# A transformer block kernel on eight cores: the two sequences of a core at 40 slots' distance instead of 4

## The chip, the cores and the metric

The kernel runs on the 8 cores of one Trainium2 chip, two dies of four cores. Each core works on its own share of the batch, and no core waits for another. The metric is the device time of the slowest core in microseconds (us). One execution was profiled: its rows show what each engine did on the slowest core. The engines are TensorE (PE; its weight loads are PEld), VectorE (DVE), ScalarE (ACT), GpSimd (POOL) and SyncE (SP), which here only starts DMAs.

## What is computed

The reference takes 16 sequences of 512 tokens with 128 features and applies four layers, each with a layer norm and a residual:

```python
x = x + attn_a(layernorm(x))   # returns xn + softmax(causal(q k / 8)) v Wo; 16 heads of 64
x = x + moe(layernorm(x))      # 8 experts, each 128 -> 128; the two best by gate, mixed
x = x + attn_b(layernorm(x))   # 16 heads of 8, scores times exp(-alpha |i - j|), not causal
x = x + moe(layernorm(x))      # the same weights as the first
```

Everything is float32 at the edges. The products that need the precision are made of two fp32r halves of each operand, so that one product is three matmuls (hi·hi, hi·lo, lo·hi; `products_of_parts`, L952 to L956).

## The kernel before

A core has two sequences, called lanes 0 and 1. Each lane has all its buffers of its own, four PSUM banks among them: three (`R`) that take scores and turned probabilities in turn, and one (`O`) for everything else. A sequence is cut into four tiles of 128 tokens.

**The slots.** The work of a lane is written as a list of 196 slots, the same for every engine, and every engine goes through the slots in order, in each first lane 0's part and then lane 1's. There is no other scheduling: an engine that waits in one lane's part holds the other lane's part behind it. The function `run` inside `hybrid_kernel` (one call at the end of each engine's block) does this:

```python
for k in range(HEAD_SLOTS[A]):
    for l in LANES:
        head_a(l, k)
for t in range(LANE_SLOTS + OFFSET * (SEQS - 1)):
    for l in LANES:
        slot(l, t - OFFSET * l)
```

The stages of a lane, in its own slots, are:

- before the slots, `head_a`: eight steps of both lanes together, with the layer norm of the input, the fused Wq·Wk weights and the first queries
- slots 0 to 67, **units of attention A** (`step_a`): 64 units (16 heads by 4 tiles of queries, 1 to 4 tiles of keys, since it is causal)
- slots 68 to 91, **tail A** (`tail_a`, `mixture`): the last values product, the projection (L1102), the residual and layer norm, the gate, the experts, the mixture
- slots 92 to 103, **head B** (`head_b`): a layer norm, queries, keys and values of attention B
- slots 104 to 171, **units of attention B** (`step_b`): 64 units (4 quads of 4 heads by 4 tiles), each with all 512 keys
- slots 172 to 195, **tail B** (`tail_b`, `mixture`): turning the heads back, projection (L1169), residual, layer norm, experts, mixture, store.

**A unit of A** goes through the engines over four slots. In slot n: TensorE makes the scores of unit n (three matmuls, 128 to 512 columns, L954 to L956) once ScalarE has copied unit n-4 out of its turned bank, and then turns the probabilities of unit n-3 (1 to 4 transposes, L1086); for that it waits until VectorE has read the scores of unit n-1 and GpSimd has scaled unit n-3. VectorE takes the reciprocal of unit n-2's sum (L800) and adds the causal mask to unit n with its row maximum (L809). ScalarE copies the turned unit n-4 (L533) and takes the exponential of unit n-1 (L541). GpSimd scales unit n-2 (L406). Besides this, TensorE makes a query (three matmuls of 512 columns) in slots with n%4 = 0, values (`values_a`) in two of 16 slots, and the product of a pair's probabilities with the values (L1058, 16 instructions) in slots with n%8 = 6.

**A unit of B** is alike: TensorE makes the scores with one matmul of 512 columns (L1140) once ScalarE has finished unit n-4, then turns unit n-3 (4 transposes, L1151) after VectorE has finished unit n-1 and GpSimd unit n-3. VectorE multiplies by the decay and takes the maximum of unit n-1 (L863), GpSimd subtracts it (L415), ScalarE takes the exponential while it copies the turned unit out (L568). The product with the values (L1115, 32 instructions) stands in slots with (n-3)%8 = 1. GpSimd also pads keys (`pad_keys`, L396), four per quad.

**The layer norm** of a tail is a chain: residual and statistics on VectorE (L819 or L873, L686, L691, L694) in its step 6, a power on GpSimd (L371) in step 7, normalising on VectorE (L700) in step 8, turning on TensorE (L962) in step 9, copying and splitting in step 10, the gate's logits in step 11. The choice of experts is 16 dependent small VectorE operations in steps 12 to 16 (`choose_experts`), the last four products are scaled by ScalarE (L595, 16 instructions) from step 18 on, while VectorE mixes the first four (L777).

**The DMAs of SP** inside the slots bring q and k of attention B into stacked form (`stack`, L344): 16 of 128 KB for a lane, four for each quad. SP goes through them in the order of `OFFSET * l + STACK_AT[g]`, and then through the stores of both lanes.

Of the kernel before, what the change touches and what calls it, by code (L numbers as in the profile page):

```python
# [60 lines left out]
GATE_STEPS = 15  # L61


OFFSET = 4
LAG = [3, 3]
P_SLOTS = [4, 4]
RAW_LANE = 1
# [38 lines left out]
def hybrid_kernel(nc, x, wq_t, wk_t, wv, wo, bwq_t, bbq, bwk_t, bbk, bwv_t, bbv, bwo_t, bbo, alpha,  # L106
# [5 lines left out]
    with ctx:  # L112
# [168 lines left out]
        def run(head_a, unit_a, tail_a, head_b, unit_b, tail_b):  # L281
            def slot(l, t):

                if 0 <= t < TAIL_A_AT:
                    unit_a(l, t)
                elif TAIL_A_AT <= t < HEAD_B_AT:
                    tail_a(l, t - TAIL_A_AT)
                elif HEAD_B_AT <= t < UNITS_B_AT:
                    head_b(l, t - HEAD_B_AT)
                elif UNITS_B_AT <= t < TAIL_B_AT:  # L290
                    unit_b(l, t - UNITS_B_AT)
                elif TAIL_B_AT <= t < LANE_SLOTS:
                    tail_b(l, t - TAIL_B_AT)
# [9 lines that stand above are left out]
        @block.sync  # L303
        def _(sp):
# [27 lines left out]
            def stack(l, g):  # L332

                feats = slice(ROW * g, ROW * g + ROW)
                if g == 0:

                    sp.wait_ge(halves_ready[l], 2)
                if g >= 2:

                    sp.wait_ge(k_padded[l], QUAD * (g - 1))  # L340
                k_place = QUADS + g % 2
                for r in range(REPS):
                    rows, q_half, k_half = slice(ROW * r, ROW * r + ROW), r // 2, 2 + r % 2
                    sp.dma_start(parts[l][rows, g:k_place + 1:k_place - g, :].bitcast(f32),  # L344
                                 qk_parts[l][feats, q_half:k_half + 1:k_half - q_half, :]).then_inc(stacked[l][g], 16)


            for _, l, g in sorted((OFFSET * l + STACK_AT[g], l, g) for l in LANES for g in range(QUADS)):
                stack(l, g)
# [924 lines left out]
```

## Time and profile before

| | |
|---|---|
| median of 2 runs | 426.16 us (425.69 to 426.62) |
| the profiled execution, its own time | 426.05 us |
| span of its slowest core, first to last instruction | 423.8 us |
| spans of the 8 cores | 420.6 to 423.8 us |
| mean granted TensorE clock of the cores | 0.975 to 0.983 |
| busy of the span | PE 92%, PEld 74%, ACT 63%, DVE 59%, POOL 46% |

The execution's own time is 2.25 us longer than the span. Busy time of PE holds the modelled ends of its matmuls: they overlap, so that the distance between two starts says more than a duration. A granted clock of 1.00 is 2.4 GHz, one of 0.50 is 1.2 GHz.

### The profile page before, as it was taken

The page shows a single profiled execution, that of the slowest core. Times are in us where ns is not written, and L with a number is a line of the kernel's source. Part 1 is how long each engine was busy: PE and PEld are TensorE (multiplying, and loading weights), DVE is VectorE, ACT ScalarE, POOL GpSimd, SP SyncE. Part 2 cuts the span into 40 slices and gives each one's busy share as a digit, 9 for nine tenths or more (in the row PEclk, how much of TensorE's full clock was granted, in tenths as well). Part 3 has the DMA queues.
Part 4 walks back from the last instruction along what each step waited for, and adds up shares of the span by engine and source line. Part 5 has one row for each costly group of instructions (what it writes and reads, how often), then busy time and mean ns, then how long its engine had stood idle before and what let it go on. Part 6 is the DMA issues. An engine that isn't in the chain of part 4 may idle for free.

```text
span 423.8 us, 9013 instructions; the slowest of 8 cores (420.6 to 423.8 us)
## 1 busy us (share of the span) xinstructions
PE 389.4 (92%) x2884; PEld 311.7 (74%) x2884; DVE 251.3 (59%) x985; ACT 268.2 (63%) x692; POOL 195.6 (46%) x315
## 2 busy tenths in 40 slices
PE   2599999999999999999899757999999999996996
PEld 2469786878787878776888635887787877864885
DVE  1857654644554455430368776877686776834684
ACT  1259987988888888883036432676565665662264
POOL 1615443433443344441000339999798797740000
PEclk9999999999999999999999996999999999998699
DMA  6610000000000000000000027212000000000001
GB/s 184 190 41 2 2 0 2 2 1 0 2 2 1 3 2 0 2 1 2 2 0 2 1 61 174 65 37 66 2 3 2 1 3 1 2 2 2 1 2 50
DMA packets 10990, 9.68 MB, mean 23 GB/s; under 512 B 2336, under 2 KB 8384, under 8 KB 10944
## 3 DMA queue, kind: packets, MB, share of 16 engines
q1 hardware_dynamic: 9744, 8.32, 7.8%
q10 hardware_dynamic: 1200, 0.79, 0.7%
q8 instruction: 24, 0.39, 0.4%
q14 instruction: 22, 0.18, 0.1%
HBM read 4.38 MB, written 0.52 MB: 12 GB/s over the span
## 4 chain that ended last, share of the span: by engine, by line
PE 79%; DVE 7%; issue 5%; ACT 3%; DMA 2%; POOL 2%; SPq 0%; DVEq 0%; POOLq 0%; ACTq 0%
PE R L1151 14%; PE O L1058 8%; PE R L1140 8%; PE R L1086 7%; PE O L1115 7%; PE R L954 6%; PE R L955 5%; PE R L956 5%; PE O L954 3%; PE O L955 3%; PE O L956 3%; PE O L1102 3%; PE O L992 2%; DMA tokens<-in 2%; DVE tokens L700 2%
## 5 line engine op out<-in xcount | busy, mean ns | idle before, releaser
L406 POOL TENSOR_SCALAR units<-units,inverse_sum 128x128 f32<-128x128 f32 (+3 forms) x128 | 67.7, 532 | 108.0 <-DVE inverse_sum L800 107.1
L809 DVE CUSTOM_DVE_ANT_0 units<-R,causal 128x128 f32<-128x128 f32 (+3 forms) x128 | 61.9, 484 | 78.4 <-issue 74.4
L568 ACT ACTIVATE probs_t<-R 128x512 f32<-128x512 f32 x128 | 75.4, 600 | 52.0 <-PE R L1151 46.4
L863 DVE CUSTOM_DVE_ANT_0 units<-R,decay 128x512 f32<-128x512 f32 x128 | 85.7, 691 | 34.7 <-issue 29.7
L415 POOL TENSOR_SCALAR units<-units,max_b 128x512 f32<-128x512 f32 x128 | 87.2, 698 | 16.5 <-DVE max_b L863 16.2
L1151 PE MATMUL R<-ident,units 128*128 128x128 f32 x512 | 78.0, 276 | 1.8 <-DVE max_b L863 1.8
L541 ACT ACTIVATE units<-units,neg_max 128x128 f32<-128x128 f32 (+3 forms) x128 | 73.0, 571 | 8.3 <-DVE neg_max L809 8.0
L1151 PEld LDWEIGHTS R<-ident,units 128*128 128x128 f32 x512 | 63.4, 142 | 12.6 <-issue 5.0
L1140 PE MATMUL R<-k_pad,parts 128*128 128x512 f32 x128 | 62.1, 492 | 4.2 <-POOL k_pad L396 4.2
L533 ACT ACTIVATE probs_t<-R 128x128 f32<-128x128 f32 (+3 forms) x128 | 55.9, 441 | 5.7 <-PE R L1086 5.7
L1086 PE MATMUL R<-ident,units 128*128 128x128 f32 x320 | 56.5, 275 | 1.5 <-POOL units L406 0.9
L954 PE MATMUL R<-parts 128*128 128x128 f32 (+3 forms) x128 | 46.6, 364 | 0.0
L1086 PEld LDWEIGHTS R<-ident,units 128*128 128x128 f32 x320 | 38.0, 140 | 6.0 <-POOL units L406 3.0
L956 PE MATMUL R<-parts 128*128 128x128 f32 (+3 forms) x128 | 41.6, 325 | 0.0
L955 PE MATMUL R<-parts 128*128 128x128 f32 (+3 forms) x128 | 41.4, 324 | 0.0
L371 POOL TENSOR_TENSOR rstd<-var_eps,minus_half 128x4 f32<-128x4 f32 x8 | 8.2, 1026 | 67.7 <-DVE var_eps L694 67.7
L1058 PE MATMUL O<-probs_t,tokens 128*64 128x512 f32 (+3 forms) x256 | 38.0, 439 | 0.4 <-issue 0.4
L1140 PEld LDWEIGHTS R<-k_pad,parts 128*128 128x128 f32 x128 | 24.7, 196 | 10.6 <-issue 9.7
L1058 PEld LDWEIGHTS O<-probs_t,tokens 128*64 128x64 f32 x256 | 17.2, 136 | 20.2 <-issue 17.5
L1115 PE MATMUL O<-probs_t,heads_a 128*32 128x256 f32 x512 | 30.9, 382 | 0.0
L954 PEld LDWEIGHTS R<-parts 128*128 128x128 f32 x128 | 24.5, 192 | 6.6 <-issue 2.4
L541 ACT ACTIVATION_READ_ACCUMULATOR units<-units,neg_max 128x1 f32 x128 | 26.2, 205 | 0.0
(129 smaller groups left out, 643.7 us busy)
## 6 DMA issues: line engine op xcount, KB each, us to landing
parts<-heads_a SPq DMA_DIRECT2D x32, 128.0 KB, 2.4
heads_a<-in SPq DMA_DIRECT2D x2, 512.0 KB, 8.7
probs_t<-in ACTq DMA_DIRECT2D x2, 256.0 KB, 6.7
tokens<-in SPq DMA_DIRECT2D x2, 256.0 KB, 7.5
probs_t<-in SPq DMA_DIRECT2D x2, 256.0 KB, 8.3
wo_sb<-in SPq DMA_DIRECT2D x1, 512.0 KB, 11.2
out<-tokens SPq DMA_DIRECT2D x4, 128.0 KB, 1.9
decay<-in SPq DMA_DIRECT2D x1, 448.0 KB, 6.2
```

Of the source, the lines that this page charges most:

```text
L406: nc.gpsimd.tensor_scalar(probs_a[l][:, m % P_SLOTS[A], 0:cols], probs_a[l][:, m % P_SLOTS[A], 0:cols], inverse_sum[l][:, m:m + 1], 1.0, A ...
L415: nc.gpsimd.tensor_scalar(logits_b[l][:, m % P_SLOTS[B], :], logits_b[l][:, m % P_SLOTS[B], :], -1.0, max_b[l][:, m:m + 1], ALU.mult, ALU. ...
L541: nc.scalar.activation(probs_a[l][:, e % P_SLOTS[A], 0:cols], probs_a[l][:, e % P_SLOTS[A], 0:cols], ACT.Exp, scale=-1.0, bias=neg_max[l][ ...
L568: nc.scalar.activation(probs_tb[l][:, t // 2 % PT_SLOTS_B, :, P * (i % 2):P * (i % 2) + P], turned_bank(l, B, t)[:, :].rearrange("p (j q) ...
L863: nc.vector.tensor_tensor_reduce(out=logits_b[l][:, e % P_SLOTS[B], :], in0=scores_bank(l, e)[:, :], in1=decay[:, first:first + SEQ], scal ...
L954: nc.tensor.matmul(to, weights_hi, moving_hi, start=True, stop=False)
L955: nc.tensor.matmul(to, weights_hi, moving_lo, start=False, stop=False)
L956: return nc.tensor.matmul(to, weights_lo, moving_hi, start=False, stop=True)
L1058: mm = nc.tensor.matmul(O[l][DK * hh:DK * hh + DK, P * j:SEQ], v_a[l][:, j, DK * (h % V_HEADS):DK * (h % V_HEADS) + DK], probs_t[l][:, h % ...
L1086: mm = nc.tensor.transpose(turned_bank(l, A, m)[:, P * j:P * j + P], probs_a[l][:, m % P_SLOTS[A], P * j:P * j + P], ident[:, :])
L1140: nc.tensor.matmul(scores_bank(l, n)[:, :], q_stack[l][:, g, P * i:P * i + P], k_pad[l][:, (QUAD * g + hh) % K_SLOTS, :], start=True, stop ...
L1151: mm = nc.tensor.transpose(turned_bank(l, B, m)[:, P * j:P * j + P], logits_b[l][:, m % P_SLOTS[B], P * j:P * j + P], ident[:, :])
```

## The change

One constant is changed:

```diff
-OFFSET = 4
+OFFSET = 40
```

`OFFSET` is used in `run` (by every engine) and in the order of SP's `stack` calls. The loop has 236 slots instead of 200. Lane 1 does in slot t what it did in slot t-36 before. No instruction is added, removed or changed, and the buffers are the same. The overlaps become, in slots of the loop:

| slots | lane 0 | lane 1 |
|---|---|---|
| 0 to 39 | units A | nothing |
| 40 to 67 | units A | units A |
| 68 to 91 | tail A | units A |
| 92 to 103 | head B | units A |
| 104 to 107 | units B | units A (the last four slots) |
| 108 to 131 | units B | tail A |
| 132 to 143 | units B | head B |
| 144 to 171 | units B | units B |
| 172 to 195 | tail B | units B |
| 196 to 211 | nothing | units B |
| 212 to 235 | nothing | tail B |

Before, both lanes were in the same stage but for four slots at each border. SP's order was lane 0 quad 0, lane 1 quad 0, lane 0 quad 1, lane 0 quad 2, lane 1 quad 1, lane 1 quad 2, lane 0 quad 3, lane 1 quad 3; it becomes lane 0's four quads and then lane 1's.

## Rows read from the trace of the kernel before

**Rows 1.** The page: busy time by engine, and the granted clock in 40 slices.

```profile
PE 389.4 (92%) x2884; PEld 311.7 (74%) x2884; DVE 251.3 (59%) x985; ACT 268.2 (63%) x692; POOL 195.6 (46%) x315
...
PEclk9999999999999999999999996999999999998699
```

**Rows 2.** The page: the chain that ended last, by engine.

```profile
PE 79%; DVE 7%; issue 5%; ACT 3%; DMA 2%; POOL 2%; SPq 0%; DVEq 0%; POOLq 0%; ACTq 0%
```

**Rows 3.** Windows: length, PE, PEld, DVE, ACT, POOL busy, clock, DMA, GB/s.

```profile
244.00:256.00 12.00, 6.28 (x30) 3.89 (x28) 7.37 (x14) 3.35 (x5) 5.16 (x7) 0.99 0.36 83
...
316.00:336.00 20.00, 20.00 (x203) 15.55 (x201) 14.15 (x46) 12.34 (x23) 17.38 (x26) 1.00 0.01 2
...
390.00:400.00 10.00, 9.56 (x36) 8.61 (x37) 5.92 (x26) 2.84 (x5) 1.01 (x1) 0.55 0.00 1
```

**Rows 4.** The chain in order of time: values products of one lane (start, us).

```profile
106.99 2.30 PE O L1058 x16
...
190.21 2.30 PE O L1058 x16
...
286.96 1.86 PE O L1115 x32
...
363.94 1.86 PE O L1115 x32
```

**Rows 5.** The chain: projection, last sum of a tail.

```profile
196.95 3.57 PE O L1102 x32
...
418.77 1.80 PE O L992 x16
```

**Rows 6.** Timeline of PE: scores of slot 1, queries of head B, experts, logits.

```profile
26.40 0.41 PE L954 MATMUL R<-parts 128*128 128x256 f32 x1
...
244.08 1.02 PE L1028 MATMUL R<-probs_t,bk_sb 128*128 128x512 f32 x2
...
401.87 0.40 PE L954 MATMUL R<-we_hi,parts 128*128 128x512 f32 x1
...
402.57 0.17 PE L954 MATMUL O<-wg_hi,parts 128*128 128x8 f32 x1
...
403.83 0.48 PE L954 MATMUL R<-we_hi,parts 128*128 128x512 f32 x1
```

**Rows 7.** The page: ScalarE's copies of turned units in A and in B.

```profile
L568 ACT ACTIVATE probs_t<-R 128x512 f32<-128x512 f32 x128 | 75.4, 600 | 52.0 <-PE R L1151 46.4
...
L533 ACT ACTIVATE probs_t<-R 128x128 f32<-128x128 f32 (+3 forms) x128 | 55.9, 441 | 5.7 <-PE R L1086 5.7
```

**Rows 8.** Timeline: a turned unit of A and its copy.

```profile
118.77 0.60 PE L1086 MATMUL R<-ident,units 128*128 128x128 f32 x4
...
119.40 0.60 ACT L533 ACTIVATE probs_t<-R 128x512 f32<-128x512 f32 x1 [0.55 <-PE R L1086]
```

**Rows 9.** Timeline: the last units of B.

```profile
375.84 0.47 PE L1140 MATMUL R<-k_pad,parts 128*128 128x512 f32 x1
...
376.49 0.69 DVE L863 CUSTOM_DVE_ANT_0 units<-R,decay 128x512 f32<-128x512 f32 x1 [0.40 <-issue]
...
377.34 0.63 PE L1151 MATMUL R<-ident,units 128*128 128x128 f32 x4 [0.24 <-DVE max_b L863]
```

**Rows 10.** Timeline and groups: steps of tail B.

```profile
385.80 0.69 DVE L873 TENSOR_TENSOR resid<-resid,O 128x512 f32<-128x512 f32 x1 [3.70 <-PE O L1169]
...
389.27 1.11 DVE L700 TENSOR_SCALAR tokens<-resid,mean_var,rstd 128x128 f32<-128x128 f32 x4 [0.46 <-POOL rstd L371]
...
390.44 1.11 PE L962 MATMUL O<-ident,tokens 128*128 128x128 f32 x4 [0.46 <-DVE tokens L700]
...
413.93 4.24 ACT L595 ACTIVATE heads_a<-R,gates 128x128 f32<-128x128 f32 x16
...
L723 DVE TENSOR_TENSOR z<-g,gm 128x32 f32<-128x32 f32 x4 | 0.8, 192 | 0.1
```

**Rows 11.** Timeline: the first padded keys of B, after SP's DMAs.

```profile
254.38 2.03 POOL L396 TENSOR_SCALAR k_pad<-parts,head_rows 128x512 fp32r<-128x512 f32 x3 [6.25 <-DMA parts<-heads_a]
```

## The prediction

> **What bounds the kernel now.** I read the page first. TensorE is busy for 389.4 of 423.8 us, the next engine for 268.2 [rows 1], and TensorE makes 79% of the chain that ended last [rows 2]. The windows tell stages apart: in the units of B a stretch of 20 us shows TensorE busy for 20.00 us at clock 1.00; at the border from head B to the units of B it shows 6.28 of 12, and at the end 9.56 of 10, but at clock 0.55 [rows 3]. So TensorE's work sets the pace in the units, and the idle time lies at the borders and in the tails.
>
> The chain in order of time gives the price of a slot. In A, a lane's slots hold one values product per eight; from the first quoted to the last are 32 slots of the loop, 83.22 us, which is 2.60 us for both lanes or 1.30 for one. In B it is 76.98 us over 40 slots, 1.92 us or 0.96 for one lane [rows 4].
>
> **Work that no order can remove.** I add up TensorE's work at full clock, by the distance between starts. Until slot 1: 26.4 us [rows 6]. A: 128 units x 1.30 = 166.4. B: 128 x 0.962 = 123.1. Tail A: 64 projection instructions are twice 3.57 = 7.1; 32 instructions of sums at 1.80/16 = 3.6 [rows 5]; eight products at 402.57 - 401.87 = 0.70 are 5.6; logits 403.83 - 402.57 = 1.26 [rows 6]; some 13 turns and biases at 0.11 are 1.4; together 19.0. Tail B has 8 projection instructions and one more turn instead of the 64: 13.2. Head B: four instructions L1028, of which two take 1.02 with the last one's way out [rows 6], so some 0.43 each, and twelve of 0.11 (3.57/32), 3.0. Sum: 26.4 + 166.4 + 123.1 + 2 x (19.0 + 13.2 + 3.0) = 386.3 us. The other 37.5 us of the span are waits and half clock. The change removes no work. At best it can remove a part of these 37.5 us, and it puts a lane alone on the engines for 40 slots at either end.
>
> **Lane 0 alone in A, 40 slots.** In a slot TensorE makes scores and then turns unit n-3; the next scores need ScalarE's copy of that unit, since it frees the PSUM bank. The turned unit takes 0.60 us to its end, the copy begins at 119.40, 0.03 after 118.77 + 0.60 [rows 8], and takes 0.44 on average [rows 7]. Today the other lane's scores and transposes fill this time. Alone nothing fills it, but for queries, values and values products, which stand in 8 of 16 slots. Price: 0.16 (the last transpose's way out, 0.60 - 4 x 0.11) + 0.44 + 0.1 of gaps = 0.70 for 8 of 16 slots, 5.6 us; in a group of 16 I add 2.3 for waits on values kept behind exponentials and on VectorE's mask of the unit before. That is 7.9/16 = 0.5 a slot, so 1.8 us instead of 1.30, and 40 x 0.5 = **20 us**. No row shows a lane alone in A. Bounds: 0.2 a slot (8 us), if half of the waits go under other work, and 0.9 a slot (36 us), if also the whole way through VectorE, ScalarE and GpSimd must be waited for. I stay with 0.5, since the copy's row is the nearest.
>
> **Lane 1 alone in B, from slot 196.** The same loop is worse here: scores 0.23 (a third of a product of three, 0.70 [rows 6]), turned unit 0.60 as in [rows 8], copy 0.60 [rows 7], gaps 0.13: 1.56 us for 7 of 8 slots; with the values product 0.23 + 0.44 + 1.86 = 2.5, under which the copy lies: 1.7 a slot against 0.96. The last units of lane 1 today show the other wait of that loop: scores at 375.84, VectorE from 376.49, turns at 377.34 [rows 9], 1.5 us from scores to the turns that follow two slots on. 12 slots with scores and turns 20.4, the quad's heads 1.0, three with turns alone 2.2: 23.6 us to the last turned unit. Bounds 18 to 30.
>
> **Tail B alone.** Today the two tails fill each other's waits, badly: TensorE falls to half clock [rows 3]. Alone it is a chain, from the last turned unit: copy, values product, heads turned twice, projection, 8 us in all (copies 0.60, the product 1.86); residual to normalised 389.27 + 1.11 - 385.80 = 4.6; turn at half clock 1.11 and two passes, 2.5 [rows 10]; logits at half clock 2.5; 16 gate operations at 0.19 and a gap, 3.8; gates turned 0.8; scaling 4.3 [rows 10]; last sum 1.0; from the end of the last sum to the end of the span 423.8 - 420.6 = 3.2 [rows 5]; products that come late at half clock 1.3. Sum 32 us (28 to 37). Both parts: 55.6 us, of which 12 x 0.96 + 13.2 = 24.7 is work that stands in the sum above: **+30.9 us**.
>
> **The mixed stages, 108 slots less the pairs of units.** Here TensorE always has the other lane's units, and the 37.5 us shrink. But engines go in order, and a unit waits behind a tail's block. The layer norm holds VectorE for 389.27 - 385.80 less the power, some 2.4 us, before it gets to the other lane; TensorE has only about one slot of work ahead. I estimate 2 us lost with units of A and 3 with B, 1 at normalising, 0.7 at splitting, 1 in gate and mixture: 4 us for tail A beside A, 6 each for tail A and tail B beside B. In head B, GpSimd waited 6.25 us for SP's DMAs [rows 11]. It still waits in its order, with the other lane's scaling behind it; two slots cover 2 to 3 us of it: 4 us each, 8. Together **24 us**, bounds 5 and 50: the lower end if the lag of three slots hides most blocks, the upper if each block costs its whole length.
>
> **Phase.** 36 more slots are no multiple of 8, so both lanes' values products now fall into the same slot, where today they alternate. ScalarE in A and GpSimd in B (17.38 of 20 us [rows 3]) are nearly full, and must catch up afterwards. 56 paired slots: **2 us** (0 to 8).
>
> **SP's order, first DMAs, stores** cost nothing: lane 0's quads come earlier than they did, lane 1's stand alone, and lane 0's store lies under lane 1's units.
>
> **Sum.** 386.3 + 20 + 30.9 + 24 + 2 = 463.2 us of span, 39 over the 423.8. The profiled execution's own time was 426.05, 2.25 over its span, and 0.1 below the median of 426.16. Forecast 463.2 + 2.25 = 465.5, **466 us**.
>
> **A rule on the clock.** In the units of B four of five long TensorE instructions are transposes, and beside them the clock stood at 1.00 [rows 3]. The Trainium skill, TensorE: Matmul & The Clock Gate, Part 4: PE-mode transpose, says that transposes do not count as TensorE work for the clock gate in the same way as other matmuls. By that rule a lane alone in B, with one other matmul in a slot, could fall to 1.2 GHz and take the 476 us of the first rival; the dense stretch does not bear it out, the thin one is untried.
>
> **The rivals.**
>
> *Half clock alone (0.10).* It was 0.55 in the tail [rows 3], after VectorE's layer norm had left TensorE without work, and four turns then took 1.11 instead of 0.60 [rows 8, 10]. For: alone, TensorE rests for part of each slot. Against: no rest is longer than 1 us. In B alone each slot's turns cost 0.5 more and the scores 0.2: 15 x 0.7 = +10, 476 us; in A alone too, where scores are three matmuls, 40 x 0.8 = +32, 508.
>
> *The blocks cost their whole length (0.12).* Mixed stages 50 instead of 24: 492. For: in-order engines, and GpSimd's 6.25 us [rows 11]. Against: three slots of lag.
>
> *Small losses all along (0.08).* A alone 0.2 a slot, mixed stages 5, end 26: 386.3 + 8 + 26 + 5 + 2.25 = 428, up to 434.
>
> *Not slower (0.04).* The lag alone hides the copies: three banks and four unit buffers let scores run ahead, so that a lane alone is bound by TensorE's own instructions. Then both alone stages lose 2 us, the tail 17, the mixed stages 3: 386.3 + 22 + 2.25 = 411. It decides from a slot of 1.4 us alone in A and 1.1 in B. Against it: scores of unit n wait by name for the copy of unit n-4, which is turned in the slot just before.
>
> **How the numbers follow.** The main case has 0.66, its own range 448 to 482. The range for 8 in 10 is 442 to 488: it leaves out the small losses and the not slower case, 0.12, and some 0.08 above. A measurement tells about 2% from no change, that is 8.5 us: faster 0.03, same 0.09 (the rest of the not slower case and most of the small losses), slower 0.88.
>
> **What would show it.** Windows of 20 us in the first 70 us after the head: TensorE's starts 1.8 us a slot apart, waits on L533. About 24 us of single units of B and then 32 of a tail at the end. In the middle, clock 1.00 throughout, VectorE blocks of the layer norm with TensorE idle behind them, and one wait on L396's DMA for each lane. Wrong it would be if lane 0 alone runs at 1.4 us a slot, or if the mixed stages take more than 30 us over their work.

## The result, and the profile after

The changed kernel takes 481.95 us (median of 11 runs) against 426.19 us before (10 runs), a ratio of 1.130, with a 95% interval of 1.128 to 1.132. It is slower, by 56 us, where 40 were forecast; 482 lies inside the range of 442 to 488, near its upper end and at the edge of the main case's own (448 to 482). Two of the 11 runs fell in a slower state of one die (497 and 515 us), and the ratio goes by the others.

The page of the profile after, the same lines as in [rows 1] and [rows 2]:

```profile
span 479.9 us, 9013 instructions; the slowest of 8 cores (476.6 to 479.9 us)
...
PE 410.0 (85%) x2884; PEld 314.4 (66%) x2884; DVE 258.9 (54%) x985; ACT 273.3 (57%) x692; POOL 198.1 (41%) x315
...
PEclk9999999999999999998889799999999979999759
...
PE 60%; issue 15%; DVE 11%; ACT 6%; POOL 3%; DMA 2%; SPq 1%; POOLq 0%; DVEq 0%; ACTq 0%
```

The instructions are the same. TensorE's share of the last chain fell from 79 to 60%, "issue" rose from 5 to 15 and VectorE from 7 to 11. The clock row now has a stretch of lowered slices in the middle, where before one slice stood alone.

The windows below are cut at slots of the loop. A slot's time is the start of VectorE's mask (L809) or decay (L863) in it. Columns as in [rows 3]. In order: lane 0 alone in A (slots 0 to 40); both in A (to 68); tail A beside A (to 92); head B beside A and the change to B (to 108); B beside tail A (to 132); B beside head B (to 144); both in B (to 172); tail B beside B (to 196); lane 1 alone in B (to 208); the last turns and tail B alone.

```profile
25.70:86.00 60.30, 54.27 (x329) 39.98 (x327) 29.26 (x134) 46.91 (x134) 20.09 (x38) 1.00 0.02 6
86.00:157.50 71.50, 69.94 (x469) 55.45 (x470) 35.42 (x172) 60.99 (x184) 28.24 (x53) 1.00 0.01 1
157.50:215.00 57.50, 53.79 (x362) 44.95 (x360) 29.86 (x137) 36.73 (x107) 13.30 (x24) 0.97 0.00 1
215.00:247.60 32.60, 25.51 (x138) 17.88 (x137) 14.46 (x57) 17.72 (x47) 15.78 (x25) 0.87 0.18 40
247.60:302.50 54.90, 48.08 (x354) 37.68 (x352) 30.84 (x103) 23.09 (x51) 21.34 (x30) 0.92 0.07 16
302.50:322.10 19.60, 15.94 (x139) 10.87 (x139) 14.28 (x43) 8.68 (x15) 12.96 (x18) 1.00 0.08 19
322.10:372.60 50.50, 48.41 (x431) 37.04 (x429) 37.04 (x119) 31.42 (x55) 43.32 (x64) 1.00 0.16 36
372.60:425.40 52.80, 43.20 (x349) 31.78 (x349) 32.26 (x109) 23.19 (x51) 23.58 (x33) 0.94 0.00 1
425.40:441.60 16.20, 14.45 (x132) 9.94 (x132) 8.87 (x31) 7.43 (x13) 8.57 (x13) 1.00 0.06 18
441.60:479.90 38.30, 23.77 (x144) 18.93 (x142) 13.63 (x57) 11.11 (x30) 2.11 (x3) 0.78 0.03 7
```

The ledger against the forecast's terms:

| stage | forecast | measured |
|---|---|---|
| A alone, 40 slots | 72 | 60.3 |
| both in A, 28 slots | 72.8 + 1 | 71.5 |
| mixed: slots 68 to 144 and 172 to 196 | work 165.5 + 24 | 217.4 |
| both in B, 28 slots | 53.8 + 1 | 50.5 |
| from slot 196 to the end | 55.6 | 54.5 |

(In the two rows with both lanes in units, the table prices every slot as a pair, but in four slots of each lane 0 only turns. So the forecast column, with 26.4 us before slot 0, adds up to 472.1 and not to 463.2. With these eight units taken out, the paired rows took 3.9 and 0.5 us more than their work where 2 were forecast, the mixed stages 217.4 - 165.5 = 51.9 where 24 were, A alone 60.3 - 52 = 8.3 where 20 were, and the end 54.5 - 24.7 = 29.8 where 30.9 were.)

So the mixed stages lost twice what was forecast, and A alone less than half. What a mixed stage looks like is in the timeline of TensorE in slots 177 to 181 of the kernel after, lane 0 in tail B, lane 1 in its units (start, us; in brackets idle time before and who ended it):

```profile
382.26 0.48 PE L1140 MATMUL R<-k_pad,parts 128*128 128x512 f32 x1
...
383.55 1.06 PE L1169 MATMUL O<-bwo_sb,probs_t 128*128 128x128 f32 x8
384.37 0.47 PE L1140 MATMUL R<-k_pad,parts 128*128 128x512 f32 x1
387.84 0.63 PE L1151 MATMUL R<-ident,units 128*128 128x128 f32 x4 [3.00 <-DVE max_b L863]
...
391.87 1.08 PE L1151 MATMUL R<-ident,units 128*128 128x128 f32 x4 [1.86 <-DVE max_b L863]
392.88 3.45 PE L1115 MATMUL O<-probs_t,heads_a 128*32 128x256 f32 x32
396.26 0.66 PE L962 MATMUL O<-ident,tokens 128*128 128x128 f32 x4
```

and of VectorE in the same place:

```profile
382.24 0.69 DVE L863 CUSTOM_DVE_ANT_0 units<-R,decay 128x512 f32<-128x512 f32 x1 [1.01 <-PE R L1140]
...
384.65 0.69 DVE L873 TENSOR_TENSOR resid<-resid,O 128x512 f32<-128x512 f32 x1 [1.71 <-PE O L1169]
385.37 0.87 DVE L686 BATCH_NORM_STATS2 stats<-resid 128x6 f32<-128x128 f32 x4
...
386.99 0.69 DVE L863 CUSTOM_DVE_ANT_0 units<-R,decay 128x512 f32<-128x512 f32 x1
...
397.59 0.69 DVE L675 TENSOR_TENSOR parts<-O,parts 128x512 fp32r<-128x512 f32 x1 [5.25 <-ACT parts L489]
```

The decay at 386.99 is of the unit whose scores TensorE made at 382.26, so that they were ready at 382.7. In VectorE's order lane 0's residual stands ahead of it. VectorE first waits 1.71 us for lane 0's projection (L1169), then works 2.3 us on residual and statistics, and TensorE's turns wait 3.00 us behind both. At normalising it is another 1.86 us, and then the same instructions take 1.08 instead of 0.63, and 3.45 instead of 1.86 [rows 4]: half clock, though one lane has units all the time. In slot 182 VectorE stands idle for 5.25 us before lane 0's split (L675), since TensorE turns lane 0's tokens (L962) only behind that slow values product.

How the 51.9 us divide can be read in part. In the five mixed windows TensorE was idle for 30.9 us. The profile puts 20.0 us of that down to VectorE's masks and decays (L809, L863) and 8.3 to GpSimd's scaling (L406), which in its turn waited for VectorE (L800). By the windows' clock, half clock took at most another 13.5 us of full-speed time (an estimate, the sum of each window's length times what its clock lacks to 1.00). In the same windows VectorE stood idle for some 25 us in front of instructions of a tail or head, as in front of L873 and L675 above, with the other lane's unit behind them in its order.

### The profile page after: what moved, and what is told of

It is laid out like the page before. It is cut to its first block, busy times and chain, and to the rows that moved or that the text cites. A ratio compares the mean times of both kernels' runs of the same rounds, so it can differ in the third digit from the quotient of the medians.

```text
span 479.9 us, 9013 instructions; the slowest of 8 cores (476.6 to 479.9 us)
## 1 busy us (share of the span) xinstructions
PE 410.0 (85%) x2884; PEld 314.4 (66%) x2884; DVE 258.9 (54%) x985; ACT 273.3 (57%) x692; POOL 198.1 (41%) x315
## 4 chain that ended last, share of the span: by engine, by line
PE 60%; issue 15%; DVE 11%; ACT 6%; POOL 3%; DMA 2%; SPq 1%; POOLq 0%; DVEq 0%; ACTq 0%
PE R L1151 10%; PE R L1086 6%; PE O L1058 5%; PE O L1115 5%; PE R L954 5%; PE R L1140 5%; PE R L955 4%; PE R L956 4%; DVE units L863 3%; PE O L1102 3%; PE O L992 3%; ACT units L541 3%; PE O L954 3%; PE O L956 2%; PE O L955 2%
## 5 line engine op out<-in xcount | busy, mean ns | idle before, releaser
L406 POOL TENSOR_SCALAR units<-units,inverse_sum 128x128 f32<-128x128 f32 (+3 forms) x128 | 68.4, 537 | 146.2 <-DVE inverse_sum L800 146.1
L568 ACT ACTIVATE probs_t<-R 128x512 f32<-128x512 f32 x128 | 76.5, 603 | 87.7 <-PE R L1151 84.1
L415 POOL TENSOR_SCALAR units<-units,max_b 128x512 f32<-128x512 f32 x128 | 89.0, 704 | 83.3 <-DVE max_b L863 83.3
L809 DVE CUSTOM_DVE_ANT_0 units<-R,causal 128x128 f32<-128x128 f32 (+3 forms) x128 | 62.1, 485 | 100.3 <-issue 78.9
L863 DVE CUSTOM_DVE_ANT_0 units<-R,decay 128x512 f32<-128x512 f32 x128 | 86.1, 688 | 47.1 <-issue 29.0
L1151 PE MATMUL R<-ident,units 128*128 128x128 f32 x512 | 79.6, 280 | 23.5 <-DVE max_b L863 22.2
L1151 PEld LDWEIGHTS R<-ident,units 128*128 128x128 f32 x512 | 60.7, 143 | 42.2 <-issue 24.4
L1086 PE MATMUL R<-ident,units 128*128 128x128 f32 x320 | 59.5, 286 | 14.6 <-POOL units L406 8.9
L533 ACT ACTIVATE probs_t<-R 128x128 f32<-128x128 f32 (+3 forms) x128 | 56.4, 443 | 25.5 <-PE R L1086 24.4
L1086 PEld LDWEIGHTS R<-ident,units 128*128 128x128 f32 x320 | 38.4, 145 | 24.3 <-POOL units L406 15.2
L954 PE MATMUL R<-parts 128*128 128x128 f32 (+3 forms) x128 | 48.0, 375 | 0.1
L955 PE MATMUL R<-parts 128*128 128x128 f32 (+3 forms) x128 | 42.0, 328 | 0.0
L956 PE MATMUL R<-parts 128*128 128x128 f32 (+3 forms) x128 | 41.9, 328 | 0.0
L1058 PE MATMUL O<-probs_t,tokens 128*64 128x512 f32 (+3 forms) x256 | 39.2, 449 | 0.2 <-issue 0.2
L1115 PE MATMUL O<-probs_t,heads_a 128*32 128x256 f32 x512 | 34.2, 412 | 0.8 <-ACT probs_t L568 0.8
L954 PEld LDWEIGHTS R<-parts 128*128 128x128 f32 x128 | 25.0, 195 | 6.5 <-issue 2.1
L955 PEld LDWEIGHTS R<-parts 128*128 128x128 f32 x128 | 25.2, 197 | 1.6 <-issue 0.2
L956 PEld LDWEIGHTS R<-parts 128*128 128x128 f32 x128 | 24.9, 194 | 1.4
```

What stands on the lines that cost most here:

```text
L406: nc.gpsimd.tensor_scalar(probs_a[l][:, m % P_SLOTS[A], 0:cols], probs_a[l][:, m % P_SLOTS[A], 0:cols], inverse_sum[l][:, m:m + 1], 1.0, A ...
L415: nc.gpsimd.tensor_scalar(logits_b[l][:, m % P_SLOTS[B], :], logits_b[l][:, m % P_SLOTS[B], :], -1.0, max_b[l][:, m:m + 1], ALU.mult, ALU. ...
L568: nc.scalar.activation(probs_tb[l][:, t // 2 % PT_SLOTS_B, :, P * (i % 2):P * (i % 2) + P], turned_bank(l, B, t)[:, :].rearrange("p (j q) ...
L863: nc.vector.tensor_tensor_reduce(out=logits_b[l][:, e % P_SLOTS[B], :], in0=scores_bank(l, e)[:, :], in1=decay[:, first:first + SEQ], scal ...
L954: nc.tensor.matmul(to, weights_hi, moving_hi, start=True, stop=False)
L955: nc.tensor.matmul(to, weights_hi, moving_lo, start=False, stop=False)
```

## The experiments

**1 and 2: distances 36 and 44.** The edit is the constant alone:

```diff
-OFFSET = 40
+OFFSET = 36   # and 44
```

> Distance 36 slots: the values products of the two lanes alternate again as at 4 (36 and 4 both leave 4 over a multiple of 8), four slots fewer stand alone at either end. By the trace after, a slot alone costs 0.2 to 0.3 us in A and about 0.4 in B over its share of work, so that alone makes it some 2.5 us shorter than at 40. Phase theory: values products that meet in one slot cost time in the 56 paired slots, so 36 should be 4 to 8 us shorter than 40, 474 to 478. Rival, phase costs nothing: 479 to 480.

> Distance 44 slots, also with alternating values products, but four slots more alone at either end than at 40. Phase theory: shorter than 40 in spite of that, 478 to 481. No phase cost: some 2.5 us longer than at 40, 484 to 485. The mean of 36 and 44 against 40 takes the alone slots out and leaves the phase.

Measured: 489.2 us (ratio 1.142, 1.135 to 1.148) and 494.6 us (1.159, 1.155 to 1.163). Both are above 40. The phase does matter, since their mean, 491.9, is 10 us over 482.0, but the other way round: where the values products of both lanes meet in one slot, the kernel is faster. Neither theory had this. The difference lies in three mixed stages that have the same number of slots at each distance (B beside tail A, B beside head B, tail B beside B). By the starts of L863 they took 59.0 + 20.8 + 56.2 = 136.0 us at 36, 54.9 + 19.6 + 52.8 = 127.3 at 40 and 59.0 + 22.2 + 54.9 = 136.1 at 44.

**3: VectorE takes the units first.** Where lane 1 is in its units and lane 0 is not, VectorE's slot is turned round (`in_units` tells whether a slot of a lane is one of its units, and `units_first` is set for VectorE alone):

```diff
-                for l in LANES:
+                tail_first = not units_first or not in_units(t - OFFSET) or in_units(t)
+                for l in (LANES if tail_first else reversed(LANES)):
                     slot(l, t - OFFSET * l)
```

> Distance 40, but where lane 0 is in a tail or head and lane 1 in its units, VectorE does lane 1's part of the slot first. Theory of order: the layer norm block hits the other lane in full only because it goes first; then the stages with lane 0 in a tail (7 us over their work in A, 16 in B by the trace after) fall to what lane 1's tail A beside lane 0's units loses, where units already go first (13): 477 to 479. Rival: the next slot's unit waits behind the block all the same, 3 us of TensorE idle stay in the tail: 481 to 483.

Measured: 480.7 us (1.127, 1.125 to 1.129), no difference from 40 that its interval shows, and between the two expectations. But the stages moved: by the starts of L809 and L863 on the profiled core, tail B beside B took 48.8 us instead of 52.8, and head B with the change to B 37.9 instead of 32.5. There the head's normalising came behind a mask of lane 1, which waited 8.24 us for TensorE's turns, and with it came later the splitting of q and k (L826, L828 in the kernel after), SP's DMAs and the first padded keys. The gain in the tail is the same on all eight cores (48.8 or 48.9). The loss in the head is not: its median over the cores is 35.0 against 32.5, and 38 on two of them, one of which sets the time. The order theory gives 4 us in a tail, as it said, and costs 2.5 to 5 in a head, which it did not say.

**4: one lane after the other**, distance 196. This prices each stage alone.

> Distance 196 slots: lane 1 begins when lane 0 has ended, so every stage of both lanes runs alone. It prices each. From the trace after: A 1.6 us a slot once filled, so 64 slots in about 100 us; B 1.35 to 1.4 a slot, about 90 us; tail B to the end about 35. With tail A some 42 and head B 20 it makes about 287 a lane, some 600 us in all. By the prediction's own prices (1.8 and 1.7 a slot) it would be 115 + 109 + 94, about 318 a lane and 660 us.

Measured, in one run: 570.5 us. The windows of lane 0 (units A; tail A and head B; units B; tail B):

```profile
25.70:124.40 98.70, 90.12 (x548) 66.63 (x547) 45.38 (x208) 76.66 (x219) 32.74 (x62) 1.00 0.01 1
124.40:184.00 59.60, 36.80 (x188) 28.23 (x189) 18.96 (x72) 12.51 (x33) 7.50 (x10) 0.79 0.08 18
184.00:261.20 77.20, 69.53 (x543) 45.85 (x541) 45.27 (x142) 37.09 (x63) 51.78 (x77) 0.96 0.07 15
261.20:295.90 34.70, 23.47 (x150) 18.93 (x149) 13.57 (x58) 11.09 (x30) 2.10 (x3) 0.80 0.00 1
```

A unit alone costs 98.7/63 = 1.57 us in A and 77.2/63 = 1.23 in B, in B below the 1.35 to 1.4 expected too; with it the whole came 30 us under the 600 expected. The units of B after the first twelve microseconds ran at full clock:

```profile
196.00:261.20 65.20, 58.67 (x495) 38.59 (x495) 37.14 (x118) 31.93 (x55) 42.97 (x64) 1.00 0.04 10
```

The timeline of TensorE and ScalarE shows why they are so cheap (a lane alone in B):

```profile
249.82 0.63 PE L1151 MATMUL R<-ident,units 128*128 128x128 f32 x4 [0.35 <-DVE max_b L863]
250.20 0.48 PE L1140 MATMUL R<-k_pad,parts 128*128 128x512 f32 x1
250.51 0.61 PE L1151 MATMUL R<-ident,units 128*128 128x128 f32 x4
...
250.48 1.27 ACT L568 ACTIVATE probs_t<-R 128x512 f32<-128x512 f32 x2
```

The scores at 250.20 start before ScalarE has begun (250.48) to copy the unit that was turned at 249.82. They wait for the unit turned one slot before that one. `pe.wait_ge(ptb_ready[l], n - LAG[B] - 1)` asks for n-4 finished units, that is units 0 to n-5. The text ahead of the prediction says "once ScalarE has finished unit n-4", for A and for B; it should be n-5.

**5 and 6: TensorE's waits filled**, at distance 40 and at 4:

```diff
+FILL_NORM = {6: 10, 8: 5}
+FILL_HEAD = 10
+            def fill(bank, times):
+                for _ in range(times):
+                    nc.tensor.matmul(bank[:, :], wv_hi[:, 0:P], wv_hi[:, SEQ:2 * SEQ], start=True, stop=True)
...
+                if k in FILL_NORM:          # both tails
+                    fill(R[l][1], FILL_NORM[k])
...
+                if k == 11:                 # head B
+                    fill(R[l][2], FILL_HEAD)
```

> Distance 40, with 15 added matmuls of 512 columns per tail (10 after the projection, 5 two steps later) and 10 in head B, into a bank that is free there, at about 0.22 us each: 11 us of TensorE instructions for each lane put where it waits for VectorE's layer norm. Clock theory: a wait of 3 us in a tail lowers the clock also where the other lane has units, and the slots behind it then pay double; with the waits filled the clock stays at 1.00 and the time falls by 6 to 12 us, to 470 to 476. Rival, the blocks alone cost and the clock follows without a price: 482 or up to 5 us more, since the added work is not all hidden.

> The same added matmuls at distance 4. There TensorE was at half clock for some 10 us in the last tail and some 7 at the start of the units of B. Clock theory: 420 to 424. Rival: no gain, 426 to 430, since the filled time lies on the path.

Measured: 481.1 us at 40 (1.130, 1.126 to 1.134), as without them; at 4, 434.1 us (1.019, 1.017 to 1.021), 8 us slower. At 40 the mean clock of the slowest core rose from 0.954 to 0.979 and nothing came back. Windows over the same stretch of tail B beside B, first with the filling, then without:

```profile
392.00:398.00 6.00, 4.76 (x54) 3.33 (x54) 2.42 (x7) 2.38 (x5) 2.07 (x4) 1.00 0.01 3
398.00:404.00 6.00, 6.00 (x29) 5.08 (x30) 2.19 (x9) 2.71 (x5) 1.36 (x2) 0.72 0.00 0
```

```profile
392.00:398.00 6.00, 5.83 (x46) 3.12 (x46) 0.75 (x3) 1.56 (x3) 1.30 (x2) 0.67 0.00 0
398.00:404.00 6.00, 4.97 (x33) 4.41 (x34) 3.20 (x13) 3.32 (x7) 1.67 (x3) 1.00 0.00 0
```

The values product ran at full clock now, and the experts' products a few microseconds later at half. The fall was moved, not removed. It now came just behind the logits, twelve matmuls of 8 columns each. But the same logits stand in the kernel after at 399.4 to 400.9, and there the products behind them ran at clock 1.00 (the last line above), so the logits alone do not bring it about.

So the 6 to 12 us of the clock theory did not come. That does not price the clock. The added matmuls are some 10 us of TensorE's time for each lane, and at distance 4 they cost 8 us; a gain at 40 that they ate up again would look like this result. What the clock costs in the mixed stages is not settled by this kernel.

**7 and 8: distances 32 and 8.**

> Distance 32 slots, a multiple of 8 like 40. 36 and 44 came out at 489 and 495, above 40, with about 0.65 us a slot between them. If the class of the distance over 8 decides (which step of a tail meets the other lane's values product), 32 lies 5 us under 40: 475 to 479. If 40 is a lucky single value, 32 lies near the line of 36 and 44: 485 to 488.

> Distance 8: the same class, but the tails of both lanes still overlap for 16 of 24 steps. Four slots more alone at either end than at 4 cost 4 x 0.3 + 4 x 0.3 = 2.4 us. Theory that the mixed stages make the loss: 428 to 436, since few slots of a tail meet units. Rival, any distance beyond 4 costs per slot alone as 36 to 44 do, 0.65 a slot: 429; a steep step above 436 would speak for an effect of the class.

Measured: 473.8 us at 32 (1.111, 1.108 to 1.115), 8 us under 40 where 5 was expected for its class: among the long distances the class theory holds, with about 1 us a slot within it. At 32, B beside head B and tail B beside B took 19.3 and 52.2 us, as at 40 (19.6 and 52.8). At 8: 470.1 us (1.104, 1.102 to 1.106), far above anything expected. Four slots more than 4 cost 44 us, and this time the step leads into the class that was the better one at 32 to 44. So the class is no rule for all distances.

By the starts of L809 and L863 the slots up to 64 took 160.3 us (161.6 at 4), and slots 128 to 168 took 1.94 us each at both distances. The loss is in the tails. Windows from slot 64 to the first unit of B and from the last units on, first at 8, then at 4:

```profile
186.00:279.30 93.30, 70.75 (x429) 59.26 (x427) 38.44 (x156) 30.41 (x86) 16.45 (x24) 0.84 0.05 12
410.00:468.30 58.30, 42.26 (x238) 35.90 (x238) 25.39 (x109) 18.95 (x54) 3.41 (x4) 0.80 0.03 10
```

```profile
187.30:255.90 68.60, 58.83 (x406) 47.70 (x406) 37.14 (x150) 27.02 (x74) 14.49 (x20) 1.00 0.06 15
377.00:423.80 46.80, 39.25 (x275) 32.73 (x274) 26.01 (x114) 19.92 (x55) 3.41 (x4) 0.88 0.04 12
```

In the first of the two stretches the clock is 1.00 at 4 and 0.84 at 8. TensorE's busy time grows by 12 us, of which some 5 are four more units of lane 1 that fall into the stretch, and its idle time by 13. Over the whole kernel, TensorE waited 16.8 us for normalised tokens (L700) at 8 and 8.4 at 4, 9.2 and 4.2 us for padded keys (L396), and 5.6 and 1.0 us for products that ScalarE scales (L595). Why a tail's steps meet so badly at 8 was not followed further.

**9 and 10: a shorter layer norm**, at distance 40 and at 4. Left out: statistics and normalising of three of the four tiles in every layer norm but the first; these tiles keep old values.

```diff
-                for i in range(TILES):
+                for i in range(TILES if (stage, j) == (A, 0) else 1):
```

(in the three loops of `deviations` and `normalise`)

> Distance 40 with three of the four tiles left out of every layer norm but the input's: statistics and normalising of tile 0 alone, the other tiles keep old values, so that 9 VectorE instructions (3 x 0.22 + 3 x 0.08 + 3 x 0.28, 1.7 us) go from each of six blocks, 10.4 us in all; nothing else changes. Block theory: the mixed stages are long because a layer norm stands in VectorE's order ahead of the other lane's unit, so at least the four blocks of 1.7 us in mixed stages come back, with the half clock behind them: 8 to 16 us less than 482, 466 to 474. Rival, the mixed stages are bound by VectorE's or TensorE's sum of work elsewhere: 0 to 4 us less.

> The same omission at distance 4. Here no unit waits behind the blocks, but each tail is a chain that holds them. If blocks matter only where units stand behind them: 0 to 4 us less than 426. If they are on the chain at 4 as well, three joint norms at 1.7 us come back: 5 us or more less, 415 to 421.

Measured: 473.5 us at 40 (1.110, 1.105 to 1.116), 8.5 less, and 420.7 at 4 (0.986, 0.983 to 0.990), 5.3 less than the runs of the kernel before beside it (426.0). The blocks are on the path in both: three joint norms gave 1.8 us each at 4, and six single ones 1.4 each at 40. By stages, in the trace at 40: 3.0 us in tail A beside A, 0.3 in B beside tail A, 1.6 in B beside head B, 0.9 in tail B beside B, and 2.4 in the tail alone. The 8.5 us are at the low end of the block theory's 8 to 16, and 2.4 of them come from a stage where no unit waits. Of the 51.9 us that the mixed stages lose, the 1.7 us taken out of each of five blocks bring back 5.8. A whole block, residual, statistics and normalising, is some 3.4 us of VectorE; at the same rate five whole blocks would bring back some 12 (an estimate). The block mechanism is real, and it is not the bulk. The run took work out of VectorE's order, and not the waits of a tail that stand in the same order; no run took those out.

**11 and 12: distances 6 and 3.**

> Distance 6. At 8 the stretch from slot 64 to 105 took 93 us instead of 69, with 0.83 of the clock, and the end after the last unit of B 58 instead of 47. If tails lose in proportion to the distance, 6 lies half way, 446 to 450. If a distance is good or bad by which steps meet, it lies off that line by over 5 us.

> Distance 3, the other side of 4. If the gain of 4 is that the steps of two tails interleave, 3 gives 424 to 432; if the loss at 8 is only the number of slots alone, 3 lies 1 us under 4.

Measured, one run each: 452.2 and 439.1 us. 6 lies 4 us above the line between 4 and 8, between its two expectations; 3 lies 13 us above 4, outside both of its own. So 4 is a minimum of those tried: the loss is not the number of slots that stand alone. From slot 64 to 105 the distances 3, 4, 6 and 8 took 75.8, 68.6, 81.1 and 93.2 us.

No version that computes the function beats the kernel before.

## Why the prediction came out as it did

The time lies inside the range in part by luck, since two large errors of opposite sign met. Against the forecast's terms A alone was 11.7 us shorter and the mixed stages 27.9 longer; the paired stages were 2.4 longer, the end 1.1 and the start 0.7 shorter. One of the prediction's own signs of being wrong came true: the mixed stages took more than 30 us over their work.

- **TensorE bounds the units, waits lie at the borders: held.** Paired units ran at 2.55 and 1.80 us a slot, with clock 1.00.
- **"20 us for lane 0 alone in A" failed.** It is 8.3. The step that failed is "the next scores need ScalarE's copy of that unit": they need the one before it, as experiment 4 shows. The wait that was priced at 0.70 us in half of the slots is not there: in these 60.3 us TensorE waited 3.1 us for VectorE's masks (L809), 1.3 for kept values (L501), 0.6 for GpSimd, and never for the copy (L533). The same slip stands in what was held against the rival "not slower"; its slots of 1.4 and 1.1 us were closer than the main case's 1.8 and 1.7 to the 1.51 and 1.35 measured. The bound of 0.2 a slot, not the 0.5 chosen, was right (60.3/40 - 1.30 = 0.21; 0.27 in the serial run).
- **B alone at 1.7 a slot failed by the same step**: 16.2/12 = 1.35 in the changed kernel, 1.23 in the serial one. The tail alone was mis-sized the other way (38.3 us from the last decay, where 32 and the three last turns, 2.2, and a heads' turn, 1.0, gave 35.2), so that the whole end, 54.5 us, came out at the forecast's 55.6.
- **The mixed stages, 24 us, is the term that was mis-sized**: they took 51.9. The mechanism as put (VectorE in order, TensorE with a slot of work ahead) is in the trace, 3.00 us idle where 3 was priced and 1.86 at normalising where 1 was. But the prediction counted the work of the blocks and hardly the waits inside a tail, which stand in the same order. Experiment 9 shows that the work is a small part of the whole; that the waits are a large one is read from the trace (some 25 us of VectorE idle in front of a tail's instructions) and not shown by a run. In slots 190 to 192, where VectorE mixes and ScalarE scales, a slot takes 2.05 us on average against 0.96 + 0.9 of TensorE's work. How the rest divides was not separated.
- **The rival "the blocks cost their whole length" had the right sum, 50 us, for a wrong reason in part**; with A alone at its own bound of 8 it gives 480.
- **"Clock 1.00 throughout" in the middle: wrong.** It was 0.87 to 0.97 in four of the five mixed stages. The rival of half clock *alone* is refuted at its own place: 1.00 in A and B alone. The rule of the Trainium skill that was weighed (TensorE: Matmul & The Clock Gate, Part 4: PE-mode transpose), that transposes do not count like other matmuls for the clock, does not show in a lane alone in B, where four of five long instructions are transposes: the clock was 1.00 over 65 us, and here the measurement decides.
- **Phase, 2 us: wrong in sign.** Paired units lost nothing by meeting: slots 40 to 64 took 2.59 us each in the kernel after against 2.73 before, and slots 144 to 168 took 1.88 against some 1.94 of paired B before (slots 128 to 168). Distance 40 is 10 us faster than the mean of 36 and 44, by what it does in the mixed stages.
- **SP's order for nothing: held.** The padded keys waited 2.9 us for the DMAs of lane 0, and once 1.8 us in lane 1's first units (L396 at 323.62; the profile names L863, though SP's DMAs had started at 319.12), less than the 4 us priced for each lane.
- **What the prediction did not weigh** is how good the overlap of two tails at distance 4 was. Tail A and head B alone take 59.6 us. At distance 4, both lanes' together took 68.6 + 4.4 = 73.0 us, from slot 64 to the first decay of lane 1 in slot 109, and four units of lane 1 (6.3 us alone) are in it. So the two overlap for 52 of 59.6 us: one chain's waits hold the other's steps. Beside units the same stretch of lane 0 (slots 64 to 105) took 94.8 us in the kernel after, where the 40 units of lane 1 in it would take 40 x 1.57 = 62.8 alone: that saves 28 of 59.6. TensorE is busy for 90 of 98.7 us already with one lane of A, so units have little room to give.

## What to carry to other kernels

Before overlapping unlike stages, price each alone with one serial run: two chains of waits can lie in each other's gaps almost for free, while a stage that fills its engine to 90% takes in little. A distance in a hand-written order is no smooth knob; 3, 4, 6 and 8 gave 439, 426, 452 and 470 us, so that which steps meet counts for more than how far apart they are. And a semaphore's count is to be turned into a unit's number with care: a count of n-4 is unit n-5, and that one step was 12 us here.

## What was not expected of the hardware

Filling TensorE's idle time in a tail with 4.0 us of matmuls (idle before turns fell from 4.9 to 2.0 us there) kept the clock at 1.00 and had it fall a few microseconds later, behind twelve matmuls of 8 columns (0.72 over 398 to 404 us), at no gain in time; without the filling it fell earlier, and the same twelve matmuls ran at 1.00. In the first paired tail and head the clock was 1.00 at distance 4 and 0.84 at distance 8. A lane alone in its units kept 1.00 with single waits of up to 0.7 us and 8.6 us of idle time in 98.7 of A.
